# One 1 MB store per transposed tile in place of two half-tile stores

## The edit

The two stores of a tile, each of 2 of the 4 column blocks (4 KB for each of 128 partitions), become one of all 4 (8 KB for each partition). It is issued where the second was, after the load, and waits for both halves. The four semaphores of half stores become one for each buffer of t_out; the waits of ScalarE and GpSimd are left in place, and now both halves of a buffer wait for the same store.

```diff
-        kept_out = [sem(f"kept_out{i}") for i in range(4)]
+        tile_out = [sem(f"tile_out{i}") for i in range(2)]
+        kept_out = [tile_out[0], tile_out[0], tile_out[1], tile_out[1]]
...
-            def store(g, k, half):
+            def store(g, k):
 
                 n = g * TILES + k
-                sp.wait_ge(half_made[half], 2 * (n + 1))
-                sp.dma_start(kept_tile(g, k)[:, 2 * half:2 * half + 2, :],
-                             t_out[:, k % 2, 2 * half:2 * half + 2, :]).then_inc(kept_out[2 * (k % 2) + half], 16)
+                sp.wait_ge(half_made[0], 2 * (n + 1))
+                sp.wait_ge(half_made[1], 2 * (n + 1))
+                sp.dma_start(kept_tile(g, k), t_out[:, k % 2, :, :]).then_inc(tile_out[k % 2], 16)
...
-                    if storing:
-                        store(*at, 0)
-
                     q = p - 1 if first and wrap else p
...
                         sp.dma_start(ring[:, s, :, :], tile.rearrange("(b p) c -> p b c", p=P)).then_inc(adj_in[s], 16)
                     if storing:
-                        store(*at, 1)
+                        store(*at)
```

## The computation

```python
h = relu(layernorm(x)); x = x + gru(relu((adj @ h) @ W_msg.T + b_msg), h)          # layer one
h = relu(layernorm(x)); x = x + (adj.T * att_weights(h, adj.T)) @ (h @ W_att.T)    # layer two
h = relu(layernorm(x)); x = x + relu((d * (adj + I) * d) @ h @ W_gcn)              # layer three
h = relu(layernorm(x)); x = x + hyperbolic(adj, h, W_hyp)                          # layer four
```

## Baseline

| | before |
|---|---|
| median of 3 runs | 1423.52 us (1421.42 to 1425.23) |
| profiled execution, its time | 1421.79 us |
| profiled execution, its span | 1420.0 us |
| mean granted TensorE clock | 0.957 of full speed |
| PE busy | 1207.9 us (85%) |
| DVE / ACT / POOL busy | 944.0 / 813.4 / 724.9 us |
| moved by DMA | 340.77 MB, mean 240 GB/s |
| read from / written to HBM | 271.19 / 69.21 MB |

### Profiler output for the unedited kernel

The page is one execution under the profiler, slowest core; times in us unless marked ns, Lnnn a source line. Parts: engine busy times, 40 slices in busy tenths (PEclk is TensorE's granted clock), DMA queues, the critical chain, the costliest instruction groups (busy, mean ns, idle before and its releaser), DMA issues.

```text
span 1420.0 us, 21554 instructions
## 1 busy us (share of the span) xinstructions
PE 1207.9 (85%) x5612; PEld 752.0 (53%) x5612; DVE 944.0 (66%) x1418; ACT 813.4 (57%) x1725; POOL 724.9 (51%) x958
## 2 busy tenths in 40 slices
PE   5799999999989999999987777777767788988893
PEld 4577777777763333333336555555544444554551
DVE  6665665566579999999977566656645444555452
ACT  3566666676665665555326556556655545465652
POOL 5544443444442333333594566666666545465654
PEclk9999999999999999999999999999989989999997
DMA  9799999999995666666656655566634456566650
GB/s 328 242 339 352 336 351 341 349 347 339 337 323 175 221 223 216 227 212 220 219 207 216 228 188 216 217 236 210 233 142 157 159 201 227 205 212 207 228 198 15
DMA packets 115534, 340.77 MB, mean 240 GB/s; under 512 B 7728, under 2 KB 17200, under 8 KB 99120
## 3 DMA queue, kind: packets, MB, share of 16 engines
q1 hardware_dynamic: 108672, 337.67, 68.9%
q10 hardware_dynamic: 6832, 2.76, 0.7%
HBM read 271.19 MB, written 69.21 MB: 240 GB/s over the span
## 4 chain that ended last, share of the span: by engine, by line
POOLq 23%; issue 13%; PE 7%; POOL 5%; DVE 1%; ACT 1%; DVEq 0%; ACTq 0%
POOLq L940 23%; PE t_ps L399 2%; PE t_ps L412 2%; PE t_ps L400 1%; PE t_ps L401 1%; POOL src_lo L960 1%; POOL rstd L950 1%; POOL sc L1065 1%; DVE t_lo L846 1%; PE acc_ps L431 1%; POOL sc L1051 1%; ACT t_hi L644 1%; PE e L356 0%; POOL sc L1032 0%; POOL nat_b L966 0%
## 5 line engine op out<-in xcount | busy, mean ns | idle before, releaser
L846 DVE TENSOR_TENSOR t_lo<-ring,t_hi 128x1024 fp32r<-128x1024 f32 x256 | 307.8, 1237 | 244.8 <-ACT t_hi L644 244.6
L399 PE MATMUL t_ps<-t_hi,src_hi 128*128 128x512 f32 x512 | 230.2, 450 | 138.4 <-DVE t_lo L846 117.0
L644 ACT ACTIVATE t_hi<-ring 128x1024 fp32r<-128x1024 f32 x256 | 256.2, 1051 | 48.9 <-PE t_ps L401 34.2
L887 DVE TENSOR_TENSOR t_lo<-t_ps,t_hi 128x512 fp32r<-128x512 f32 x256 | 172.0, 687 | 145.9 <-ACT t_hi L695 145.6
L1097 POOL TENSOR_TENSOR t_out<-t_hi,t_lo 128x512 f32<-128x512 f32 x128 | 166.7, 1305 | 194.0 <-DVE t_lo L887 187.1
L431 PE MATMUL acc_ps<-att_p,nat_a 128*128 128x512 f32 x512 | 239.4, 606 | 7.8 <-POOL att_p L1122 5.5
L399 PEld LDWEIGHTS t_ps<-t_hi,src_hi 128*128 128x128 f32 x512 | 101.9, 199 | 243.5 <-DVE t_lo L846 171.9
L400 PE MATMUL t_ps<-t_hi,src_lo 128*128 128x512 f32 x512 | 211.8, 414 | 0.0
L401 PE MATMUL t_ps<-t_lo,src_hi 128*128 128x512 f32 x512 | 211.8, 414 | 0.0
L1122 POOL TENSOR_TENSOR att_p<-att_w,ring 128x512 f32<-128x512 f32 x64 | 85.7, 1339 | 172.4 <-DVE att_w L878 139.8
L695 ACT ACTIVATE t_hi<-t_ps 128x512 fp32r<-128x512 f32 x256 | 149.7, 606 | 35.8 <-PE t_ps L468 33.2
(11 more groups left out here) (174 smaller groups left out, 1696.9 us busy)
## 6 DMA issues: line engine op xcount, KB each, us to landing
ring<-in_adj_dram SPq DMA_DIRECT2D x128, 1024.0 KB, 6.4
ring<-kept SPq DMA_DIRECT2D x128, 1024.0 KB, 4.8
kept<-t_out SPq DMA_DIRECT2D x128, 512.0 KB, 8.0
x_all<-in_x_dram SPq DMA_DIRECT2D x8, 256.0 KB, 9.6
out_dram<-x_new ACTq DMA_DIRECT2D x8, 256.0 KB, 4.1
w_nat<-in_L_gnn_W_ih_dram ACTq DMA_DIRECT2D x1, 192.0 KB, 4.8
w_nat<-in_L_gnn_W_hh_dram ACTq DMA_DIRECT2D x1, 192.0 KB, 6.8
w_nat<-in_L_gnn_W_msg_dram ACTq DMA_DIRECT2D x1, 64.0 KB, 2.6
```

The source lines that it names most:

```text
L399: nc.tensor.matmul(acc[:, :], src_hi[:, jb, :], hi, start=start, stop=False)
L644: nc.scalar.activation(pair(t_hi2, t_hi, h), ring_pair(h), ACT.Copy).then_inc(hi_ready, 2)
L846: nc.vector.tensor_tensor(pair(t_lo2, t_lo, h), ring_pair(h), pair(t_hi2, t_hi, h).bitcast(F32), ALU.subtract).then_inc(lo_ready, 2)
L887: nc.vector.tensor_tensor(t_lo[:, jb % LAG, :], t_ps[jb % LAG][:, :], t_hi[:, jb % LAG, :].bitcast(F32), ALU.subtract).then_inc(lo_ready, 1)
```

## On the chip

Run time went up by 2.1%.

The changed kernel took 1452.67 us (median of 4 runs), beside 1422.47 us for the kernel before (median of 4, three of them in the table above). The ratio is 1.0209 with a 95% interval of 1.0172 to 1.0246: 30 us slower. One run of the changed kernel, 1474.09 us, was a slow execution and is left out of the ratio; the other three have a median of 1451.29 us.

The account below looks back on a forecast made before the run. The prediction took layer one's DMA engines and TensorE to be near their limits. 13 us of added waiting less 7 us of saved packets made 6 us slower, 1430 us, range 1413 to 1452.

Parts of the forecast that it names:

- Direction and mechanism: Layer one: the first half leaves half a tile (3 us) later, behind the next load, and frees only with the second; slower 0.43.
- The cost of the wait: Layer one: the queue runs dry where ScalarE or GpSimd also have row sums and GRU steps; 0.2 us per tile, 13 us.
- 8 us from the load's issue to the landed store: Layer one queue: load and store take 2 MB at 347 GB/s, 6.0 us, and landing about 1.9 us more.
- 7.9 us to the moment when ScalarE wants the buffer: Layer one staging buffer: ScalarE wants it one period (6.1 us a tile) and some 1.8 us after the load's issue.
- the four PSUM tiles: Layer one: they absorb a little of the waiting for the staging buffer; no size of their own given.
- The saving in packets: Layer one stores: 128 packets fewer per tile over 16 engines save 0.1 us of 6.1, at most 7 us in 64 tiles.
- the fixed cost that reads of 2 KB and 8 KB runs implied: Queue 1: a 2 KB packet costs 102 ns, an 8 KB one 368 ns, so about 13 ns per packet is fixed.
- The other side: Layer one: PSUM tiles absorb every wait and the fixed packet cost comes back in full, 1416 us; faster 0.26.

## Looking back

### Why the prediction was wrong

The kernel came out 30 us slower (1452.67 us against 1422.47), where 1430 us was forecast, 6 us slower, with a range that ended at 1452.

**Main cause.** The whole store of a tile now stands in the DMA queue behind the 1 MB load of the next tile, and the staging buffer, of which there are two, is free only when it has landed. ScalarE and GpSimd together wait for it 143.7 us in 250 us of layer one, where they waited 32.6, and a tile takes 6.58 us instead of 6.10. With nothing changed but the order of the two issues, store ahead of load, the store landed 5.3 us after its issue instead of 8.1, the waits fell to 4.7 us, and the kernel took 1409.0 us, some 44 us less. (The load then leaves later, since it stands behind a store that waits for the finished tile; no engine waited for it from 150 to 400 us.) The Trainium skill, DMA: Bandwidth & Descriptors, section on queues, rings and completion order, says that each DMA engine consumes the descriptors of a ring in order. By that rule a store that stands behind a 1 MB load starts later by what is left of that load, and the trace agrees, 8.1 against 5.3 us.

**Direction and mechanism: right.** The prediction said that the first half leaves later, behind the load, and comes free only with the second, and that this costs more than the packets save. Each of the two was tried alone, with two stores of 4 KB runs per tile. With the late issue alone the kernel took 1453.8 us and with the joint release alone 1446.5 us, beside 1419.3 before; with both, 1467.0 us.

**The cost of the wait: mis-sized, and this is the step that failed.** It was put at 0.2 us per tile, 13 us in all. The kernel that has both delays but keeps the 4 KB stores shows it by itself: 48 us, or 0.75 us per tile. The prediction laid two numbers side by side, 8 us from the load's issue to the landed store and 7.9 us to the moment when ScalarE wants the buffer (of which 1.8 us named no row), and read near equality as little harm, with waits only where ScalarE or GpSimd also have row sums and GRU steps. But the 8 us were counted as if store and load left together and the queue were empty. In the trace of the changed kernel the store is issued 0.7 to 1.5 us after the load, while the store of the tile before is still out, and lands another 8.1 us later, about 9 us from the load's issue. For a load issued at 273.04 us ScalarE wanted the buffer at 281.8, 8.7 us later, and got it at 283.5, 10.4 us later. It waited 27 times in 38 tiles and stood still 1.8 us per tile (66.9 us in all; 0.6 us per tile before). The sum also leaned on the four PSUM tiles to take up such waits. They did not take up all of it: TensorE's weight loads for the products waited 16.8 us for VectorE's part of the split, where it had been 1.2 us, and PE was busy 226 of 250 us after 239.

**The saving in packets: right in sign, half the size or less.** It was put at 7 us at most, 0.1 us per tile, from the fixed cost that reads of 2 KB and 8 KB runs implied. At the same place of issue and the same release, one store with 8 KB runs beats two with 4 KB by 14 us (1452.7 against 1467.0; 21 us by the ratios), and by 0.29 us of packet time per tile (978 us against 996 in the whole kernel; packet time is the share of the span in which the queue's packets kept the DMA engines busy, times the span). Against the kernel before, which took 978 us too, the changed kernel saved no packet time at all: the schedule took back what the larger transfers gave. The fixed cost of a read packet was taken for a store's, and the sum left out the 16 small packets that go with every transfer (144 packets fewer per tile, where it counted 128); the runs don't part the length of the runs from the number of transfers, since both changed together.

**The other side.** The forecast's strongest way to a faster kernel was that waits are absorbed and the packet cost comes back: 1416 us. A faster kernel exists, but not in this order of issue: with the merged store ahead of the load it took 1409.0 us, and the waits for stores were 4.7 us. Whether it is faster by the packets, as that way had it, or by the order is not shown.

### What to carry to other kernels

When two transfers are merged, the merged one can only start when its last part is ready and its source is free only when all has landed: with two staging buffers, compare the time from the load's issue to the landed store, from trace rows with the issue delay and the queue in it, with the time until the buffer is wanted, and take near equality as a stall in most tiles. A transfer that frees a scarce buffer goes into the queue ahead of one that has slots to spare, here the store (two buffers) ahead of the load (four slots). The Trainium skill, DMA: Bandwidth & Descriptors, rules for kernel authors, advises 1 MiB or more per transfer for bandwidth; the runs here agree on bandwidth (14 us back at equal schedule), yet the merged store made the kernel 2.1% slower with the store behind the load. With it ahead the kernel was 0.9% faster than before, of which the part owed to the merging was not measured.

### What the runs showed of the hardware

Two things were larger than expected. The order of two issues on one queue, about 1 us apart, moved a store's landing by 2.8 us (8.1 to 5.3), and the whole kernel by 44 us of 1450. And at the same place of issue a 1 MB store as one transfer with 8 KB runs took 0.29 us less packet time per tile than as two with 4 KB. The order told in packet time as well: the same merged stores and loads took 978 us of it in the whole kernel with the store behind the load and 952 us (67.5% of 1410.2 us) with it ahead. From 150 to 400 us queue 1 moved 354 GB/s with the store ahead of the load (share 0.97), after 345 at a share of 1.00 before: a DMA share of 1.00 did not mean that no more of these bytes could be moved, once in fewer packets and another order. What in a packet or a transfer takes that time was not tried.
